# Attention block on eight cores: inputs turned and split earlier in each window step, two weight casts moved behind the first turned keys

**Trace summary.** The page is one execution under the profiler, slowest core; times in us unless marked ns, Lnnn a source line. Parts: engine busy times, 40 slices in busy tenths (PEclk is TensorE's granted clock), DMA queues, the critical chain, the costliest instruction groups (busy, mean ns, idle before and its releaser), DMA issues.

```text
span 408.7 us, 6355 instructions; the slowest of 8 cores (399.5 to 408.7 us)
## 1 busy us (share of the span) xinstructions
PE 344.8 (84%) x2236; PEld 273.7 (67%) x2236; DVE 284.3 (70%) x648; ACT 214.4 (52%) x516; POOL 110.4 (27%) x96
## 2 busy tenths in 40 slices
PE   0889909999798999878898788999887998689897
PEld 0424708886565768767677677789865787678695
DVE  5769999784633334579996757747899996644824
ACT  0675492212334243377876765345446877874351
POOL 2100000002240115667743010117337760104210
PEclk9999968996689999999999989999989999989999
DMA  7920060400005000300043001200000000000000
GB/s 150 262 85 3 0 208 0 155 1 1 2 0 175 17 0 0 122 0 3 2 154 134 20 7 57 78 2 0 2 0 2 1 7 10 7 6 9 14 28 26
DMA packets 14319, 17.85 MB, mean 44 GB/s; under 512 B 1474, under 2 KB 12716, under 8 KB 14288
## 3 DMA queue, kind: packets, MB, share of 16 engines
q1 hardware_dynamic: 14288, 17.45, 13.7%
HBM read 16.13 MB, written 0.66 MB: 41 GB/s over the span
## 4 chain that ended last, share of the span: by engine, by line
PE 33%; DVE 16%; issue 12%; ACT 7%; POOL 1%; DVEq 0%; ACTq 0%; POOLq 0%
PE d_ps L1468 5%; PE qk_ps L1444 5%; PE a_ps L1444 3%; DVE SM L1850 3%; PE d_ps L1587 3%; PE o_ps L1536 3%; PE a_ps L1475 3%; DVE HT L1933 2%; ACT SM L1635 2%; PE d_ps L1558 2%; PE a_ps L1453 2%; PE d_ps L1511 2%; PE a_ps L1437 2%; PE d_ps L1453 2%; ACT PT L1602 1%
## 5 line engine op out<-in xcount | busy, mean ns | idle before, releaser
L1714 POOL TENSOR_TENSOR Rn<-Ssum,Half 128x16 f32<-128x16 f32 (+1 forms) x11 | 30.8, 2796 | 67.1 <-DVE Ssum L1822 67.1
L1635 ACT ACTIVATE SM<-SM,Nb 128x256 f32<-128x256 f32 (+1 forms) x80 | 38.7, 489 | 14.0 <-DVE Nb L1850 13.9
L1444 PE MATMUL qk_ps<-Wqkv,XT 128*128 128x512 f32 x126 | 33.9, 419 | 3.2 <-DVEq L1840 3.2
L438 PE MATMUL m_a_ps<-m_Comb,SS 128*128 128x256 f32 x96 | 26.3, 440 | 10.3 <-DVE SS L790 10.3
L438 PEld LDWEIGHTS m_a_ps<-m_Comb,SS 128*128 128x128 f32 x96 | 21.3, 226 | 15.0 <-DVE SS L790 10.7
L1850 DVE CUSTOM_DVE_ANT_0 SM<-d_ps,Mk 128x256 f32<-128x256 f32 (+1 forms) x80 | 28.0, 405 | 4.2 <-PE d_ps L1511 3.5
L1444 PEld LDWEIGHTS qk_ps<-Wqkv,XT 128*128 128x128 f32 x126 | 24.1, 197 | 9.8 <-issue 4.0
L1724 POOL TENSOR_TENSOR Rd<-Ve,Half 128x1 f32<-128x1 f32 x10 | 5.5, 555 | 86.3 <-DVE Ve L1915 86.3
L743 POOL TENSOR_TENSOR m_Rd<-m_Rd,Half 128x3 f32<-128x3 f32 x2 | 1.7, 856 | 100.0 <-DVE m_Rd L796 100.0
L1602 ACT ACTIVATE PT<-a_ps 128x512 f32<-128x512 f32 (+1 forms) x40 | 21.0, 572 | 12.4 <-PE a_ps L1523 12.4
L1536 PE MATMUL o_ps<-PT,V 128*64 128x128 f32 x304 | 22.8, 294 | 4.9 <-ACT PT L1602 4.9
(11 more groups left out here) (220 smaller groups left out, 826.0 us busy)
## 6 DMA issues: line engine op xcount, KB each, us to landing
Stage<-wqkv SPq DMA_DIRECT2D x2, 1536.0 KB, 7.4
W1Stage<-w SPq DMA_DIRECT2D x2, 1364.0 KB, 6.7
Stage<-w SPq DMA_DIRECT2D x2, 640.0 KB
m_X<-x SPq DMA_DIRECT2D x8, 128.0 KB, 3.6
MixerMlp<-state_in SPq DMA_DIRECT2D x1, 1024.0 KB, 8.7
MixerMlp<-state_out_t SPq DMA_DIRECT2D x1, 1024.0 KB, 12.0
MixerMlp<-up_wt SPq DMA_DIRECT2D x1, 1024.0 KB, 5.2
MixerMlp<-down_wt SPq DMA_DIRECT2D x1, 1024.0 KB, 8.2
```

What stands on the lines that cost most here:

```text
L438: last = nc.tensor.matmul(bank[:, 0:D], SS[:, k, c, w * P:(w + 1) * P], Comb[:, k, c, :], start=(i == 0), stop=(i == K * NC - 1))
L1444: last = nc.tensor.matmul(bank, lhs[x][c], Wqkv[y][:, c, part * INNER:(part + 1) * INNER], start=(c == 0 and (x, y) == HIGH_LOW[0]), stop= ...
L1635: last = nc.scalar.activation(s, s, ACT.Exp, bias=Nb[:, two(w), 2 * u + i:2 * u + i + 1], scale=-1.0, accum_out=Rs[:, two(w), head:head + 1])
L1714: nc.gpsimd.tensor_tensor(Rn[:, heads(w)], Ssum[:, heads(w)], Half[:, heads(w)], ALU.pow).then_inc(rn_done, 1)
```

**Timings so far.**

| | before |
|---|---|
| times of two runs | 410.86 us and 437.76 us (median 424.31 us) |
| profiled execution, own time | 410.86 us |
| its span on the slowest core (core 6) | 408.7 us |
| spans of the eight cores | 399.5 to 408.7 us |
| mean granted TensorE clock of the cores | 0.954 (core 6) to 0.978 (core 3) |
| PE busy, PEld busy | 344.8 us (84%), 273.7 us (67%) |
| DVE busy | 284.3 us (70%) |
| ACT busy, POOL busy | 214.4 us (52%), 110.4 us (27%) |

**Computes.**

```python
h = shift_token(x)                        # second half of the features from the token before
q, k, v = split(h @ wqkv)                 # 8 heads of 64
q, k = l2norm(q) * qs, l2norm(k) * ksc
q, k = rotary_xpos(q, k)
sim = einsum('bhwid,bhwjd->bhwij', bq * 8, bk)   # window of 128, own and previous keys
attn = softmax(where(mask, -max, sim))
x = x + (attn @ bv) @ wo
h = layernorm(shift_token(x)) * lg + lb
a, g = split(h @ w1 + b1)
x = x + (a * gelu(g)) @ w2 + b2
```

**Patch.** Two moves in the list of steps; no operation is added or dropped. Ahead of the first layer's loop, the second pair of W1 casts goes from ahead of `mixLn`, `kq` of window 0 and `xT` of window 2 to behind them. In the loop, `xT` of window s + 3 goes from behind the second scores and the squares to behind the first scores, and `xTlow` of it to behind the first scores' maxima and the reciprocals.

```diff
     projected(0, 1, ("qk", "sq", "v"))
+    steps.extend([("mixLn", 0, 1), ("kq", 0, 0), ("xT", 0, 2)])
     steps.extend(("highW1", 0, j) for j in W1_ORDER[2:])
-    steps.extend([("mixLn", 0, 1), ("kq", 0, 0), ("xT", 0, 2)])
     projected(0, 1, ("rotSum", "rotSin"))
     steps.append(("xTlow", 0, 2))
     projected(0, 1, ("rot",))
@@
             steps.append(("sim", layer, s, 0))
+            if s + 3 < NW:
+                steps.append(("xT", layer, s + 3))
             if s:
                 steps.append(("recip", layer, before))
+            if s + 3 < NW:
+                steps.append(("xTlow", layer, s + 3))
             if ahead:
                 steps.append(("qk", layer, s + 2))
@@
             steps.append(("sim", layer, s, 1))
             if ahead:
                 projected(layer, s + 2, ("sq",))
-            if s + 3 < NW:
-                projected(layer, s + 3, ("xT", "xTlow"))
             if ahead:
                 projected(layer, s + 2, ROTARY)
```

**Forecast.** VectorE was taken to set the pace, so only its idle time could be gained: 0.9 + 0.6 + 0.4 + 0.3 + 0.3 = 2.5 us, taken as 2.0 us off 410.9 us, giving 408.9 us, range 405.0 to 413.5 us.

**After the run.** Run time went down by 1.4%.

| | before | after |
|---|---|---|
| median of all executions | 417.37 us (12) | 408.79 us (14) |
| lowest to highest | 407.48 to 442.78 us | 401.19 to 432.88 us |
| profiled execution, own time | 410.86 us | 403.79 us |
| span of its slowest core, granted clock | 408.7 us, 0.954 (core 6) | 401.5 us, 0.966 (core 7) |
| PE busy, DVE busy | 344.8 us, 284.3 us | 339.3 us, 282.7 us |

The ratio of after to before is 0.986 with a 95% interval of 0.9797 to 0.9923: faster by 0.8 to 2.0%. The medians above also hold executions in which the cores of one die ran at a lower clock; the ratio leaves those out.

A forecast was written before the change was run, and what follows sets the result against it.

The forecast's parts named there:

- The casts: Ahead of layer one, VectorE's 0.91 us idle goes with the casts behind; the projection starts about 0.9 us earlier.
- Step 0 of layer one: At s = 0 the low half, moved ahead, falls into VectorE's 1.23 us wait for the second scores; gain 0.6 us.
- Step 1 of both layers: At s = 1 VectorE is full; TensorE's turned keys go earlier, gaining 0.4 us, and about 0.3 us in layer two.
- Layer two, step 0: At s = 0 of layer two there is 0.29 us of idle time to fill; gain 0.3 us.
- What would be returned: Later stages, dense on TensorE, may return part of the 2.5 us sum, so 2.0 us was taken.
- The slower side: Second scores' maxima behind the low half in four steps (4 x 0.6 = 2.5 us), no idle filled: 413.3 us.
- The clock: Over 2% slower only if the slowest core's granted clock also falls; chance of over 2% slower 0.03.

**Why the prediction was right in direction and too small in size.**

**The main cause.** The kernel became faster, by 1.4% (ratio 0.986, 0.9797 to 0.9923), because the inputs' low halves left VectorE's path and ScalarE's copies of the turned keys and inputs came ahead of its casts. The low half now runs while VectorE would stand held or waiting. Measured between VectorE's sums of squares on the shortest core of each profile, the loop's move took 0.57, 0.57, 0.39 and 0.57 us off the four steps that it touches, and the casts' move 1.0 us off the stretch ahead of them, 3.1 us together. Run alone, the move in the loop gave a ratio of 0.9909 (0.9869 to 0.995) and the casts 0.9955 (0.9926 to 0.9984). The forecast was 2.0 us off 410.9 us, 0.5%; even the lower end of the interval is 0.8%. That its 408.9 us lies beside the median of 408.79 us is luck, as the median of before was 417.37 us.

**The casts, 0.9 us forecast.** The prediction read it from VectorE's wait of 0.91 us for ScalarE's copy of the input. Right: with the casts alone moved the next projection started 8.78 us after the one before it instead of 9.79 us, and nothing of it was given back. The transposes that the loop's move adds ahead of that projection fell into TensorE's wait, as forecast: the wait is 1.32 us with the casts alone moved and 0.96 us with both.

**Step 0 of layer one, 0.6 us forecast.** The size was right (0.57 us), the place wrong. The low half was to fall into VectorE's wait of 1.23 us for the second scores. That wait stayed at 1.21 us. What shrank was the low half of W1 ahead of it, from 1.56 to 0.99 us, since it had been held by GpSimd: in both kernels it ends 0.72 to 0.73 us behind GpSimd's product.

**Step 1 of both layers, 0.4 and 0.3 us forecast.** This is the step that failed, in size and in reason. It said that VectorE is full, 11.64 of 12.00 us, so that its order hardly matters, and let only 0.36 us of idle time be filled. Measured were 0.57 us in each layer, the whole length of the low half. VectorE wasn't full: 3.0 us of its busy time at s = 1 of layer one was waiting for GpSimd, as cutting GpSimd's two products short showed (an operation of 2.92 us took 1.22 us, another of 1.75 us took 0.43 us). A second subtraction of 0.42 us beside the moved one cost nothing at s = 1 of layer one and 0.08 us in layer two; one of the same length put where the low half used to be cost 0.44 and 0.46 us. The hold by GpSimd isn't needed for the gain: with the products cut short VectorE waits 1.56 us for the second scores instead, and the low half moved ahead of that wait still saved 0.58 us.

The Trainium skill, page "SBUF — State Buffer", section "Who interferes with whom", states that a VectorE instruction with two SBUF inputs contends with a GpSimd instruction that reads SBUF, that one with at most one SBUF input outside the two-port modes doesn't, and that the first to issue goes through. By that rule the low half of Wo waits and the inputs' low half, from PSUM, doesn't; the trace agrees, with 2.34 us and 0.41 us beside the same GpSimd product.

**Layer two, step 0, 0.3 us forecast.** The trace had 0.29 us of idle time to fill, 0.39 us came. Where the other 0.1 us came from was not tested.

**What would be returned, 0.5 us forecast.** The prediction took 2.0 us for its sum of 2.5 us, since TensorE is dense later. Nothing was returned: from s = 1 on, the sums of squares stand as far apart as before up to layer two (13.3 and 65.2 us), and the steps of layer two gained theirs on top.

**The slower side** didn't come: the second maxima did stand behind the low half in all four steps, but at s = 1 they started no later against the last sum of squares, since the operation ahead of them got shorter by as much. Its four times 0.6 us are 2.4 us, which its 413.3 us holds, and not 2.5 us.

**The clock, forecast at nothing.** The prediction let the granted clock in on the slower side only. With the casts at their old place (before, the loop's move alone, and before with GpSimd's products cut short) TensorE waits 1.87 to 1.89 us for the copied keys ahead of the first scores of layer one, and on 14 of the 24 cores of these profiles its clock then falls to 1.2 GHz for 3 to 6 us. That costs the stretch 0.6 to 1.0 us on eleven of them and 2.4 to 2.5 us on three. In the five profiles with the casts moved the wait is 0.56 us, and the clock falls in that stretch on none of 40 cores. So besides its 1.0 us the casts' move goes with clock that comes back, worth 0.6 us on the mean of those 24 cores. That the shorter wait is the reason was not tested by itself, and ten cores with the long wait kept their clock. The loop's move may lose some: at s = 1 of layer two the clock falls on 24 of 40 cores with it and on none of 24 without it, which cost 0.7 us on one of the changed kernel's eight cores and on six of eight with the loop's move alone.

**What stays open.** The order explains 3.1 us; the timed ratio means 3 to 8 us (0.8 to 2.0% of some 408 us). The rest goes with the granted clock. Over the cores' spans on record for these kernels, the mean was 403.3 us at a mean clock of 0.966 before (136 spans, taken beside the experiments) and 398.1 us at 0.973 after (56 spans). A line through the spans of before, after and the two single moves against their clock, with one slope for all (299 us for each unit of clock), leaves 0.6 us for the casts, 2.2 us for the loop and 3.1 us for both, where the stretches say 1.0, 2.1 and 3.1 us; the other 2.1 us is the 0.007 of clock. About 0.6 us of it is the fall of the clock ahead of layer one, if the profiles stand for the other executions. Whether the new order earns the rest or the executions happened to have it stays open; the casts alone had 0.973 too, the loop alone 0.970. In the two profiled executions 4.6 us of the 7.2 us between the slowest cores lies ahead of anything the change touches: the projection of window 1 starts at 166.6 us in one and at 162.0 us in the other.

**What to carry to other kernels.**

A full engine in the busy shares can be a waiting engine: compare the same instruction at several places (0.86 us here, 0.99, 1.56 and 2.52 us there) before calling it saturated, and look at what GpSimd does beside the long ones. Then try moving work with a PSUM operand in front of the instruction that is held, instead of behind it; here that cost nothing at s = 1 of layer one. But it can change who comes first, as the 0.68 us at s = 0 shows. Measure such a move from one recurring instruction to the next on cores at the same granted clock, and count beside it on how many cores the clock falls, since the time of the slowest core moves more with the clock than with half a per cent of reordering.

**What the runs showed of the hardware that I had not expected.**

- VectorE operations between SBUF tiles were held by GpSimd's products to the same end: the low half of Wo ended 1.07, 1.09 and 1.09 us behind the product with durations of 2.92, 2.34 and 1.88 us, and took 1.22 us with nothing beside it. The profile's spans of GpSimd are rough, but these three agree within 0.02 us, and the 1.22 us shows the hold without them.
- The order of arrival decided who waited, and 0.10 us was enough: 0.34 us ahead of GpSimd, the low half of W1 took 0.99 us and the product 2.41 us; 0.10 us behind it, 2.52 us and 1.90 us. An addition of 0.42 us of work ahead of it cost 0.68 us at that place.
- What a fall of the granted clock costs depends on the engine that sets the pace. The 12.4 us up to s = 0 of layer one on core 3 before had a mean clock of 0.86, where core 6 had 1.00 and took 11.75 us. At s = 0 of layer two cores with a mean clock of 0.87 and of 1.00 took the same 13.56 us.

```profile
core 3: us, PE busy (x) PEld busy (x) DVE busy (x) ACT busy (x) POOL busy (x), PEclk, DMA share, GB/s
163.39:175.79 12.40, 9.50 (x66) 7.51 (x64) 9.20 (x28) 9.21 (x20) 7.69 (x3) 0.86 0.15 38
```
